# Biases of a mixture-of-experts tail in three groups of TensorE's rows, with three pair loads under way

### What is the reference?

```python
def _L0_ffn_ref(x, gate_w, W1, b1, W2, b2, W3, b3, Wl, bl):    # x: 1250 tokens of 768
    scores = softmax(xt @ gate_w.T)                            # 32 experts
    topk_w, topk_idx = top_k(scores, 2)
    topk_w = topk_w / (topk_w.sum(-1, keepdims=True) + 1e-20)
    h = gelu(einsum('nd,edh->enh', xt, W1) + b1[:, None, :])
    h = gelu(einsum('enh,ehg->eng', h, W2) + b2[:, None, :])
    z = einsum('eng,egb->enb', h, W3) + b3[:, None, :]
    out_all = einsum('enb,ebo->eno', z, Wl) + bl[:, None, :]   # bl: 32 x 768
    sel = take_along_axis(out_all.transpose(1, 0, 2), topk_idx[:, :, None], axis=1)
    return (sel * topk_w[:, :, None]).sum(axis=1)

x = x + gnn(layernorm(x), src, dst)
x = x + _L0_ffn_ref(layernorm(x))
```

### Which lines change?

SyncE waits for pair load t-3 before it issues load t, for t from 3 to 7. `bln` is loaded three times, into partitions 0 to 31, 32 to 63 and 64 to 95. The gates are turned three tiles at a time, in four transposes instead of ten, all into one bank, and are copied in two pieces instead of three. Each tile's bias matmuls use the group of 32 rows of TensorE's array that its place in the trio gives, through `tile_position`; the first three tiles' matmuls are issued in the order of the output half, then the tile. ScalarE's queue issues two loads more at the start.

```diff
--- before.py
+++ after.py
@@ -187,7 +187,7 @@
         slb = carve(ohf, NT * P, [NT, 2, 2, NX], BF16)
         msum = carve(sm, NT * 6 * NX, [NT, NX], BF16)
         rkm = carve(sm, NT * 6 * NX + NT * NX // 2, [3, 2, NX])
-        gmT = carve(hres, 16 * HID, [NP], parts=NX)
+        gmT = carve(hres, 16 * HID, [4, P], parts=3 * NX)
         slw = carve(hres, 16 * HID + NP, [NT * 2, 3, NX], BF16)
         assert NT * P + NT * 2 * NX <= SLOTS * P
 
@@ -274,7 +274,7 @@
         rden = sb("rden", [P, NT, H])
         gateT = sb("gateT", [P, C6, NX])
         bT = sb("bT", [P, 3, HC, NX])
-        bln = sb("bln", [NX, F])
+        bln = sb("bln", [3 * NX, F])
         mx8 = sb("mx8", [P, NT, 8])
         ix8 = sb("ix8", [P, NT, 8], U32)
         ixf = sb("ixf", [P, NT, 2])
@@ -454,6 +454,8 @@
                 sp.wait_ge(y_out[i], 16 * (NX // 2))
             for t in range(NT + YR - 1):
                 if t < NT:
+                    if 3 <= t < YR:
+                        sp.wait_ge(ypair_in[t - 3], 16)
                     if t >= YR:
                         sp.wait_ge(sum_ready, t - YR + 1)
                     sp.dma_start(ypair[t % YR][0:rows(t), :],
@@ -1202,7 +1204,8 @@
             act.dma_start(gate_n[:, :], gate_w).then_inc(small_in, 16)
             for k, w in enumerate((b1, b2, b3)):
                 act.dma_start(bn[:, k, :], w).then_inc(small_in, 16)
-            act.dma_start(bln[:, :], bl).then_inc(small_in, 16)
+            for r in range(3):
+                act.dma_start(bln[r * NX:(r + 1) * NX, :], bl).then_inc(small_in, 16)
 
             def deviation(t, var_ready, sd_ready):
                 act.wait_ge(var_ready, t + 1)
@@ -1383,10 +1386,9 @@
                                          bias=at_col(bT[:, k, m, :], e)).then_inc(extra_step, 1)
 
             act.wait_ge(gm_turned, 1)
-            for i in range(3):
-                n = min(512, NP - 512 * i)
-                a.activation(gmT[:, 512 * i:512 * i + n], banks[1 + i][0:NX, 0:n], ACT.Copy).then_inc(gmT_ready, 1)
-
+            a.activation(gmT[:, 0:3, :].rearrange("p g n -> p (g n)"), banks[1][0:3 * NX, 0:3 * P], ACT.Copy)\
+                .then_inc(gmT_ready, 1)
+            a.activation(gmT[0:NX, 3, :], banks[1][0:NX, 3 * P:4 * P], ACT.Copy).then_inc(gmT_ready, 1)
 
         @block.tensor
         def _(pe):
@@ -1428,7 +1430,7 @@
                 if t + 1 < NT:
                     turn1(t + 1)
                 if t == 6:
-                    pe.wait_ge(small_in, 16 * 5)
+                    pe.wait_ge(small_in, 16 * 7)
                     pe.wait_ge(first_taken, 2)
                     for c in range(C6):
                         T.transpose(banks[1][:, c * NX:(c + 1) * NX], chunks(gate_n[:, :], c), ident[0:NX, 0:NX])
@@ -1612,15 +1614,11 @@
             ranks(3)
             slots(3)
 
-            def biases(ts):
-                for t in ts:
-                    if t >= 3:
-
-                        pe.wait_ge(base_ready, 2 * (t - 2))
-                    for i in range(2):
-                        ins = T.matmul(bias_bank(t, i), gmT[:, t * P:(t + 1) * P],
-                                       bln[:, i * F // 2:(i + 1) * F // 2], start=True, stop=True)
-                    ins.then_inc(bias_done, 1)
+            def bias(t, i):
+
+                r = NX * (t % 3)
+                return T.matmul(bias_bank(t, i), gmT[r:r + NX, t // 3, :], bln[r:r + NX, i * F // 2:(i + 1) * F // 2],
+                                start=True, stop=True, tile_position=(r, 0))
 
             def turn(e, q, s):
 
@@ -1726,11 +1724,21 @@
             pe.wait_ge(ya_ready, NX)
             pe.wait_ge(yd_ready, NX)
             pe.wait_ge(gm_ready, 1)
-            for t in range(NT):
-                ins = T.transpose(banks[1 + t // 4][0:NX, P * (t % 4):P * (t % 4) + P], gm[:, t, :], ident[:, :])
+            for n in range(4):
+                lo, hi = TRIOS[n]
+                ins = T.transpose(banks[1][0:(hi - lo) * NX, P * n:P * n + P],
+                                  gm[:, lo:hi, :].rearrange("p t n -> p (t n)"), ident[:, :])
             ins.then_inc(gm_turned, 1)
-            pe.wait_ge(gmT_ready, 3)
-            biases(range(NT))
+            pe.wait_ge(gmT_ready, 2)
+            for i in range(2):
+                for t in range(3):
+                    ins = bias(t, i)
+                    if i == 1:
+                        ins.then_inc(bias_done, 1)
+            for t in range(3, NT):
+                pe.wait_ge(base_ready, 2 * (t - 2))
+                bias(t, 0)
+                bias(t, 1).then_inc(bias_done, 1)
 
 
 # ---- launch: one core; inputs and outputs as the reference has them ----
```

### What does the profiler show before the change?

The page is one execution under the profiler, slowest core; times in us unless marked ns, Lnnn a source line. Parts: engine busy times, 40 slices in busy tenths (PEclk is TensorE's granted clock), DMA queues, the critical chain, the costliest instruction groups (busy, mean ns, idle before and its releaser), DMA issues.

```text
span 648.2 us, 9932 instructions
## 1 busy us (share of the span) xinstructions
PE 576.1 (89%) x3131; PEld 428.3 (66%) x3131; DVE 380.2 (59%) x819; ACT 227.1 (35%) x589; POOL 283.3 (44%) x371
## 2 busy tenths in 40 slices
PE   0883899999999999977984999999999999999892
PEld 0772455555555555557974888888888888888450
DVE  3787689789889899979965222222222222221287
ACT  1563334934334334215522333333333333333100
POOL 2304777777777777239345133333333333321100
PEclk9995799999999999987865999999999999999855
DMA  8864999998988998431265499999999999992395
GB/s 255 300 263 147 313 314 312 360 369 311 312 308 280 320 309 310 134 126 78 99 228 169 154 317 336 335 316 332 312 334 323 329 329 328 318 334 90 121 413 209
DMA packets 58872, 175.77 MB, mean 271 GB/s; under 512 B 10271, under 2 KB 27063, under 8 KB 58323
## 3 DMA queue, kind: packets, MB, share of 16 engines
q1 hardware_dynamic: 38995, 95.90, 42.2%
q0 software_dynamic: 17680, 79.05, 34.4%
q10 hardware_dynamic: 2160, 0.37, 0.3%
HBM read 160.64 MB, written 24.45 MB: 286 GB/s over the span
## 4 chain that ended last, share of the span: by engine, by line
PE 71%; DVE 13%; issue 6%; POOL 4%; DMA 3%; ACTq 1%; ACT 1%; DVEq 0%; POOLq 0%
PE bank L1488 26%; PE bank L1673 14%; PE bank L1640 13%; PE bank L1647 9%; PE duo L1415 4%; POOL ring L530 4%; DMA ring<-edge_rows,si 2%; DVE xs L1179 2%; PE bank L1590 2%; PE bank L1621 2%; DVE bns L651 2%; DVE ring L948 1%; DVE aggw L927 1%; DVE xs L1067 1%; DVE aggw L671 1%
## 5 line engine op out<-in xcount | busy, mean ns | idle before, releaser
L1488 PE MATMUL bank<-ring,ohr 128*128 128x390 f32 x628 | 211.1, 498 | 4.8 <-DVE ring L794 4.8
L530 POOL DMA_INDIRECT ring<-edge_rows,si x157 | 157.5, 1003 | 80.4 <-PE bank L1488 32.8
L1488 PEld LDWEIGHTS bank<-ring,ohr 128*128 128x128 f32 x628 | 119.8, 192 | 91.5 <-issue 8.9
L794 DVE TENSOR_TENSOR ring<-ring,duo 128x780 f32<-128x780 f32 x157 | 147.0, 957 | 1.2 <-ACT duo L1255 1.2
L593 POOL DMA_INDIRECT y<-ring,so x32 | 32.6, 1019 | 157.4 <-DVE ring L1088 149.8
L1081 DVE TENSOR_SCALAR ring<-bank,bT 128x128 f32<-128x128 f32 x64 | 22.2, 350 | 109.5 <-PE bank L1647 107.0
L1415 PE MATMUL duo<-ident,ring 128*128 128x128 f32 x312 | 47.9, 295 | 18.8 <-DVE ring L948 8.5
L1088 DVE TENSOR_SCALAR ring<-bank,slot_v 128x384 f32<-128x384 f32 x32 | 19.8, 618 | 74.9 <-PE bank L1673 74.9
L1415 PEld LDWEIGHTS duo<-ident,ring 128*128 128x128 f32 x312 | 39.0, 153 | 21.9 <-DVE ring L948 10.2
L1244 ACT ACTIVATE ohr<-iota_p,ndm 128x128 f32<-128x128 f16 x157 | 49.6, 387 | 6.6 <-DVE flags L759 6.6
L1640 PE MATMUL bank<-ring,aggw 128*128 128x128 f32 x384 | 46.3, 278 | 0.0
(11 more groups left out here) (220 smaller groups left out, 771.3 us busy)
## 6 DMA issues: line engine op xcount, KB each, us to landing
aggw<-in_L_ffn_W SPq DMA_DIRECT2D x16, 768.0 KB, 4.7
aggw<-in_L_ffn_Wl SPq DMA_DIRECT2D x16, 768.0 KB, 10.1
aggw<-in_L_ffn_W SPq DMA_DIRECT2D x32, 256.0 KB, 6.5
ring<-y SPq DMA_DIRECT2D x9, 768.0 KB, 9.3
ring<-in_L_ffn_W SPq DMA_DIRECT2D x8, 768.0 KB, 4.8
ring<-in_L_ffn_Wl SPq DMA_DIRECT2D x8, 768.0 KB, 10.0
hres<-in_L_ffn_W SPq DMA_DIRECT2D x8, 768.0 KB, 4.8
hres<-in_L_ffn_Wl SPq DMA_DIRECT2D x8, 768.0 KB, 10.1
```

The source lines that it names most:

```text
L530: g.indirect_dma_start(ring[:, j % SLOTS * FX:(j % SLOTS + 1) * FX], None, h_dram, bass.IndirectOffsetOnAxis(si[:, j:j + 1], 0), bounds_ch ...
L794: v.tensor_tensor(G[:, k, :, 1:DX], G[:, k, :, 1:DX], w.unsqueeze(2).broadcast_to([P, H, D1]), ALU.mult).then_inc(mult_done, 1)
L1488: ins = T.matmul(pair(g, i), ohr[:, j % SLOTS, :], G[:, j % SLOTS, i * HH:(i + 1) * HH, 1:DX], start=(j == GROUPS[g]), stop=(j == GROUPS[g ...
```

### How long did it take before?

| | before |
|---|---|
| measured time, median of 3 runs | 649.63 us (649.33 to 649.97) |
| profiled execution | 649.95 us |
| its span | 648.2 us |
| PE (TensorE matmul) busy | 576.1 us, 89% |
| DVE (VectorE) busy | 380.2 us, 59% |
| ACT (ScalarE) busy | 227.1 us, 35% |
| POOL (GpSimd) busy | 283.3 us, 44% |
| granted TensorE clock, 609.7 to 645 us | 0.50 to 0.52 of full |
| DMA, 620 to 634 us | 398 GB/s |
| DMA, 634 to 645 us | 214 GB/s |

### What happened to the run time?

New time over old: 0.9947, so faster.

The changed kernel takes 645.96 us, the median of 18 runs (644.5 to 648.56), against 649.57 us for the kernel before in its 18 runs (646.46 to 651.25). The ratio is 0.9947, 95% interval 0.9937 to 0.9957: faster by 0.5%, which is 3.6 us by the medians and 3.4 us by the ratio. The profiled execution has a span of 644.1 us, 4.1 us under that of the kernel before.

The account below looks back on a forecast made before the run. The prediction took the fourth tile's bias to release VectorE's run of additions, which sets the end. Additions 5.1 us earlier and a start 0.95 us later sum to -4.1, giving 645.5 us, 80% range 644.0 to 647.8.

Parts of the forecast that it names:

- The bias of the fourth tile: End of the kernel before: its addition, done at 620.87 us, starts VectorE's run of pair additions; the pair loads don't hold it.
- Four transposes and two copies: Ahead of the biases: about 0.6 us of 1.25 and 0.6 of 1.33 go, so biases start near 608.4 us.
- Three groups work at the same time: Bias matmuls on TensorE: the first three tiles take two matmuls' time, 2.56 us, to 611.0 us.
- The run of additions starts 5.1 us earlier: VectorE at the end: fourth tile's addition ends near 615.8 us, first pair landed at 614.9, and the run keeps its pace.
- The loads are served in order: Pair loads: first lands about 4.3 us after issue, about 1.3 us more per load; three under way keep the queue full.
- The time from the last addition to the end: Last store at the end: no change in it entered the sum of -5.1 and +0.95 us.
- the way to the other side: Strongest opposing case: groups don't overlap, fourth bias gains only 1.2 us, start costs 0.95, held stores 0.7; 650.1 us.
- The two loads more at the start: ScalarE's queue at the start: they delay the first layer norm by about 0.95 us, in a chain without slack.

### Why was the prediction right, and where a term of it was not?

The main cause of the 3.4 to 3.6 us gained is that the biases of the first tiles are computed in three groups of TensorE's rows instead of one. With all tiles in one group, everything else as changed, the kernel took 648.31 us, 0.9976 of before; with three groups it took 645.96 us, 0.9947. So about 1.9 us of the gain (0.0029 of 650, about 1 us either way by the two intervals) are the groups', and the other 1.6 us come with the rest. Of that, the traces put most in the shorter turn and copies of the gates: with all tiles in one group the first bias matmul started 1.34 us earlier after the last scaling of an expert's output than in the kernel before, and the first addition of a pair of `y`'s rows 1.75 us earlier.

How much of the 1.9 us is the overlap itself is not shown. With three groups the matmuls overlap and TensorE's granted clock stayed full for 5.3 us after the first (2.4 to 5.3 in three traces); with one group they don't overlap and it fell to half after 0.9 us. An estimate from records at full clock (2.85 us for eight, 0.32 us for each further one) gives 6.4 us from the first bias matmul to the end of the fourth tile's addition without overlap, and the first pair landed 6.65 us after that matmul. So had the clock stayed full, the kernel with one group might have been about as fast.

The forecast was 645.5 us (644.0 to 647.8); 645.96 us was measured. Its steps:

- The bias of the fourth tile, not a load, holds VectorE's run of additions in the kernel before. Right: the kernel before with only three loads under way had the same first addition, 14.75 us after the last scaling against 14.72, and a ratio of 0.9992 (0.9982 to 1.0003). The first load, issued at 610.64 in the kernel before, had landed about 4.3 us later, near 615, and its addition began at 620.87.
- Four transposes and two copies in place of ten and three bring the first bias matmul 1.3 us ahead. Right: 2.21 us after the last scaling instead of 3.54.
- Three groups work at the same time. Right, and better than forecast: the six matmuls took 1.57 us, where 2.56 was taken from the pace at half clock, and their records start in threes within 0.01 us. The clock was still full. At full clock four matmuls of the last expert layer, of the same 384 columns, take 2.85 us in eight records that start 0.32 us apart, so that six one after another would take 4.1 us, an estimate, 2.6 times as long as measured. The Trainium skill, page "TensorE: Matmul & The Clock Gate", section "Why this matters for your kernels", says that matmuls on few rows, put into groups of rows of their own, run concurrently, and gives 3.07 times for four tiles; for three tiles the trace agrees in kind.
- The run of additions starts 5.1 us earlier, released by the fourth tile's bias. Counted from the last scaling, it started 5.77 us earlier (8.95 us after it instead of 14.72), and its release was another. The fourth bias was added 7.61 us after the scaling, where 9.65 was forecast at half clock. VectorE then waited 1.35 us for the first pair, whose load follows the last scatter; it was there after 8.9 us, near the 8.75 forecast. From there on the last scatter and the first load set the start, not the bias.
- The loads are served in order, so that fewer under way don't change the first landing. Right for the first: with eight under way in the changed kernel it landed about 4.5 us after its issue, with three 4.4 us. Three under way kept the DMA engines as busy as eight, 1.01 from 620 to 634 us in both. The step of 1.3 us per load was read too low: (14.1 - 4.3) / 7 is 1.4, and each load was also issued about 0.5 us after the one before; the loads' spacing used for the run, 1.8 us, has both. The Trainium skill, page "DMA: Bandwidth & Descriptors", section "Queues, rings and completion order", says that each DMA engine takes the descriptors of a ring in their order, though the writes may finish in another; the landing times agree with the first half, and no run here shows the second.
- The time from the last addition to the end was taken as unchanged. This was the missing term: 4.15 us in the trace instead of 3.07. Loads and stores now share 5 us less, and the DMA engines are busy at 1.01 to the last addition (0.54 in the kernel before, from 634 us on). After it they still moved 0.98 MB, an estimate from 237 GB/s over 4.15 us; in the kernel before it was 0.30 MB (99 GB/s over 3.07 us), as much as the last store's 294 KB alone. So stores had piled up. A part goes with the wait for loads: under it the first store went out at 624.27 us instead of soon after 617.6, while with eight loads under way it went out at 617.64, 0.51 MB were left and the end came 3.27 us after the last addition. That part rests on single traces, as both kernels have the same median, 645.96 us. The forecast named held stores only as a part of the way to the other side.
- The two loads more at the start cost 0.95 us, kept to the end. (ScalarE's queue issues thirteen loads ahead of its first table load in the kernel before, not eight; the sum doesn't use the count.) The table load began 0.81 us later, close enough, and the delay was still there at 69 us, 0.87 us on average. That it reaches the end isn't shown: the last scaling was 0.56 us later in the one trace, but over six traces it scatters from 605.74 to 607.88 us whatever the start, and with the two copies loaded later the kernel had a ratio of 0.9942 (0.9928 to 0.9957), which allows both the whole cost and none.

The sum in the trace: +0.56 to the last scaling, -5.77 from there to the first addition of a pair, +0.03 in the additions, +1.08 in the last store, together -4.10 us, of which the medians show 3.6. The forecast had +0.95 and -5.1, -4.1. So the total was right partly by luck, as terms offset each other: the store, left out, took 1.08 us, while the first addition came 0.67 us sooner after the scaling than forecast and the last scaling 0.39 us less late. The feared case, in which the groups don't overlap, was put at 650.1 us; with all tiles in one group of rows it took 648.31 us. Its three terms were a bias 1.2 us earlier, 0.95 us lost at the start and 0.7 us of held stores. In the trace the first addition of a pair came 1.75 us earlier after the last scaling, the last scaling was at 606.06 us against 606.15, and the end came 3.00 us after the last addition against 3.07, so neither loss shows.

### What carries over to other kernels?

When a run on one engine sets the end, look for what releases its first step: here four small bias products in a line on TensorE held back 24 us of VectorE work, and in three groups of rows the first six of them were done in 1.57 us. Read the clock with it: how fast a line of matmuls is depends on how long the granted clock stays full, and here that went with the arrangement. After such a gain, find the next release (here the last scatter and the first load behind it, 7.3 us in the chain of waits) and look at what now shares the shorter time: here 0.98 MB of stores were left after the last addition instead of 0.30 MB. A limit on loads under way did nothing for the first load (4.4 us with three, 4.5 us with eight), and it held back the first store by 6.6 us.

### What did the runs show that was not expected?

The granted clock fell at different times although the bias matmuls have the same size. With one tile after another on 32 rows, back to back and TensorE busy all the time, it fell to half 0.4 us after the first of them in the kernel before (610.1) and 0.9 us after in the kernel with one group of rows (609.1). The first of these, by stretches (PEclk is the granted clock):

```profile
core 0: us, PE busy (x) PEld busy (x) DVE busy (x) ACT busy (x) POOL busy (x), PEclk, DMA share, GB/s
609.70:610.10 0.40, 0.40 (x1) 0.28 (x2) 0.00 (x0) 0.00 (x0) 0.00 (x0) 1.00 0.42 169
610.10:615.00 4.90, 4.90 (x9) 2.64 (x8) 1.20 (x3) 0.00 (x0) 0.00 (x0) 0.50 0.66 228
...
```

With three groups at once it stayed full until about 614.2 us in the changed kernel, 5.3 us after the first, although TensorE had stood idle for 1.1 us in between; with eight loads under way in the changed kernel 5.1 us, and with the second and third copy of the biases loaded later 2.4 us, until 612.5. So the arrangement went with a later fall in every trace; by how much varied, and why isn't shown. In the last of these kernels the fourth tile's bias was added from 615.71 on and the first addition of a pair followed at 616.69, still 8.81 us after the last scaling: the first load, issued at 612.50, can't have landed before 616.6 (4.1 us, the shortest of this trace), so the earlier fall cost next to nothing there. Also, the last scatter took between 3.0 and 3.8 us from its start on GpSimd to the first pair load's issue, with the same code, and that passes straight into the end once the first load sets it.
